# Decoder layer with product-key experts on one core: two running sums of expert rows for each token tile

## The chip, the cores and the metric

One Trainium2 chip, one of its cores. The metric is the device time of one execution in microseconds, as the median of several runs. The engines are named as in the profile: PE is TensorE, DVE is VectorE, ACT is ScalarE, POOL is GpSimd, SP is SyncE.

## The reference, cut to what matters

A decoder layer over eight sequences ("batches") of 512 tokens of 512 features, all in float32: causal self-attention, cross-attention to 120 context tokens, and a feed-forward part, each followed by a residual and a layer norm. The feed-forward part is a gated MLP plus a mixture of single-row experts. For every token, four heads pick 8 experts each out of 8192:

```python
down = down_embed[indices]
up = up_embed[indices]
w = jnp.einsum('btd,bthkd->bthk', hidden_states, down)
w = jax.nn.silu(w) * jax.nn.softmax(scores, axis=-1)
experts_states = jnp.einsum('bthk,bthkd->btd', w, up)
mlp = jax.nn.silu(hidden_states @ Wg.T) * (hidden_states @ Wu.T) @ Wd.T
return mlp + experts_states
```

So each token gets the weighted sum of 32 rows of `up_embed`. This sum is what the change touches.

## The kernel before, in words

A batch is four tiles of 128 tokens, tokens on partitions. For each tile there are 32 gathers, one for each of the token's picks: an indirect DMA, issued by POOL (line 1248), brings for all 128 tokens a row of 1024 values, the expert's down row and up row side by side, into one of 16 slots of `rowsG`. 32 gathers a tile make 128 a batch.

The work on them is cut into 16 units a batch, a unit being one head of one tile (8 rows, four units a tile), and each unit into 18 steps of `expert_step`: eight dot products of the down rows with the token (line 1058), the weights by way of an activation on ScalarE (lines 1072 to 1093), and eight additions (line 1105), each of which takes an up row times its weight and adds it to the tile's buffer `y3`. DVE runs these steps in the order in which the program is written. Eight units are done in the MLP stage of their own batch (12 or 13 steps before each of its last twelve products `hidden`). The other eight, of tiles 2 and 3, are deferred into the next batch's attention: the table `PLACES` says how many steps stand at each place there (behind the rotations, behind the maxima, during self-attention, between the residuals). The deferred units of the last batch are summed by PE instead (line 740). In the attention of seven batches out of eight there are thus 64 additions that belong to the batch before.

The order on each engine is the written one; between engines semaphores decide. `link(ins)` marks an instruction of DVE and lets the next wait for its end (semaphore `dve_chain`). The semaphore `rows_used` counts pairs of rows that are used up. It does two things: an even addition waits by it for the odd one before it, and POOL waits by it until a pair of slots of `rowsG` is free before it gathers into them (line 1244 and on). An odd addition waits for the even one before it by `link`. Inside the loop over batches the value that `rows_used` must reach depends on the batch, so a register instruction (line 1104) computes it ahead of the wait; a `link` waits for a constant.

Around the additions stand, on DVE: `rope` (lines 919 to 924, the rotation of queries and keys), `maxima` (line 938), `divide` and `invert_sums` (953 to 964), `residual` (996 and the norm behind it to 989) and `finish` (1114 to 1124), which ends the batch before, just ahead of the routing of the batch at hand. ScalarE's activations for the deferred weights (line 759) stand between its exponentials of the attention scores, in one queue: an activation that waits for its dot products holds up the exponentials behind it.

Of the kernel before, what the change touches and what calls it, by code (L numbers as in the profile page):

```python
# [148 lines left out]
def at(b, per_batch, k):  # L149

    return b * per_batch + k
# [7 lines left out]
def decoder_layer(nc, x_tok, x_feat, ctx_feat, pieces, keys, table, rows, cols, consts, out, NB=B):  # L159
    with ExitStack() as ctx:  # L160
# [54 lines left out]
        hid = [qT[:, 2], qT[:, 3]]  # L215

        diags = qT[:, :, :].rearrange("p c (e k) -> p (c e) k", k=P).rearrange("p (u e) k -> p u e k", u=2)
        rowsG = sb("rowsG", [P, SLOTS, EROW])
        nmax = sb("nmax", [P, TT, 2 * PAIRS, CC])
        nleft = sb("nleft", [P, TT, 2 * PAIRS, CC])  # L220
# [179 lines left out]
        def _(pe):  # L400
# [333 lines left out]
            for q in range(NOW_UNITS, EUNITS):  # L734
                t, h = divmod(q, EH)
                for e in range(TOPK):
                    g = q * TOPK + e
                    pe.wait_ge(row_in[g % SLOTS], at(NB - 1, 16 * (GATHERS // SLOTS), 16 * (g // SLOTS + 1)))
                    pe.wait_ge(diag_ready, (q - NOW_UNITS) * TOPK + e + 1)
                    last = mm(accs[t], lhsT=diags[:, q % 2, e, :], rhs=rowsG[:, g % SLOTS, D:EROW],  # L740
                              start=(h == 0 and e == 0), stop=(h == EH - 1 and e == TOPK - 1))
                    if e % 2 == 1:
                        last.then_inc(rows_used, 1)


        @block.scalar
        def _(act):
# [136 lines left out]
            for q in range(NOW_UNITS, EUNITS):  # L884
                expert_silu(NB - 1, q)
                if q == NOW_UNITS:
                    act.wait_ge(down_done, CHUNKS * NB)
                if q >= NOW_UNITS + 2:
                    act.wait_ge(rows_used, at(NB - 1, GATHERS // 2, (q - 1) * TOPK // 2))
                act.wait_ge(weights_ready, q - NOW_UNITS + 1)  # L890
                for e in range(TOPK):
                    column = q % EH * TOPK + e
                    nc.scalar.activation(diags[:, q % 2, e, :], identf[:, :], ACT.Identity,
                                         scale=gvalid[:, q // EH, column:column + 1]).then_inc(diag_ready, 1)
# [3 lines left out]
        def _(dve):  # L898
# [163 lines left out]
            def expert_step(b, n, sums_here=True):  # L1062
# [31 lines left out]
                elif sums_here:  # L1094
                    e = s - TOPK - 2
                    g = q * TOPK + e
                    e += h * TOPK
                    base = y3[:, t, :]
                    if e == 0 and q < NOW_UNITS:
                        base = x2[:, t, :]  # L1100
                        if earlier(b):
                            dve.wait_ge(out_done[t], at(b, 16, 0))
                    if e % 2 == 0 and e > 0:
                        dve.wait_ge(rows_used, at(b, GATHERS // 2, g // 2))
                    ins = v.scalar_tensor_tensor(out=y3[:, t, :], in0=rowsG[:, g % SLOTS, D:EROW],  # L1105
                                                 scalar=gvalid[:, t, e:e + 1], in1=base, op0=ALU.mult, op1=ALU.add)
                    if e % 2 == 0:
                        link(ins)
                    else:
                        ins.then_inc(rows_used, 1)  # L1110

            def finish(b):

                link(v.tensor_reduce(out=glsum[:, :], in_=glast[:, :, :], axis=AX.X, op=ALU.add))
                dve.wait_ge(rows_used, at(b, GATHERS // 2, GATHERS // 2))
                for t in range(TT):
                    link(v.scalar_tensor_tensor(out=y3[:, t, :], in0=last_up[:, :], scalar=glsum[:, t:t + 1],
                                                in1=y3[:, t, :], op0=ALU.mult, op1=ALU.add))
                    norm_stats(y3[:, t, :], t)
                norm_scale(TT)  # L1120
                for t in range(TT):
                    norm_apply(y3[:, t, :], y3[:, t, :], t).then_inc(out_ready, 1)
# [5 lines left out]
            def add_mlp(b):  # L1128

                dve.wait_ge(down_done, at(b, CHUNKS, CHUNKS))  # L1130
                dve.wait_ge(rows_used, at(b, GATHERS // 2, NOW // 2))
                for t in range(TT):
                    begun = t * EH < NOW_UNITS
                    if not begun and earlier(b):
                        dve.wait_ge(out_done[t], at(b, 16, 0))
                    v.tensor_tensor(y3[:, t, :], y3[:, t, :] if begun else x2[:, t, :], accs[t],
                                    ALU.add).then_inc(acc_taken, 1)
                dve.wait_ge(acc_taken, at(b, TT, TT))
# [87 lines left out]
            for n in range(NOW_STEPS + PLACES[START], EUNITS * STEPS):  # L1226
                expert_step(NB - 1, n, sums_here=False)
            for t in range(NOW_UNITS // EH, TT):
                dve.wait_ge(rows_used, at(NB - 1, GATHERS // 2, (t + 1) * SEL // 2))
                link(v.tensor_tensor(y3[:, t, :], y3[:, t, :], accs[t], ALU.add))  # L1230
            finish(NB - 1)

# [2 lines left out]
        def _(pool):  # L1235
            g = nc.gpsimd

            def gather(b, n):

                t, e = divmod(n, SEL)  # L1240
                if n % 2 == 0:

                    if n >= SLOTS or earlier(b):
                        pool.wait_ge(rows_used, at(b, GATHERS // 2, (n - SLOTS) // 2 + 1))
                    if e == 0:
                        pool.wait_ge(idx_ready, at(b, TT, t + 1))
                    pool.sem_inc(pool_gate, 1)
# [112 lines left out]
```

## Time and profile before

| | |
|---|---|
| median of 3 runs | 3492.22 us (3490.51 to 3496.76) |
| the profiled execution, its own time | 3491.45 us |
| its span in the trace | 3489.7 us |
| granted TensorE clock, mean | 0.946 |
| busy: PE, DVE, POOL, ACT | 92%, 79%, 38%, 18% |
| additions of line 1105 | 960 |
| dot products of line 1058 | 1024, mean 728 ns |

A batch in the steady state has these stretches (from the one that begins at 1503 us): the end of the batch before and the routing to about 1564, where DVE has no gap; the MLP from 1564 to 1688; rotations and maxima to about 1762; self-attention to 1808; the first output projection and norm; cross-attention; the second norm, which ends near 1927. Busy shares are means over all of them. "Chain" is the list of pieces that set the end, followed back from the last instruction. In it a piece is cut where the next begins, so that a piece's start may lie behind the instruction's own start in the timeline by the time that both overlap.

### The profile page before, as it was taken

To read this page: it belongs to the slowest core of one execution; us is meant where nothing else is said; L and a number is where in the kernel's file an instruction comes from. 1 tells how busy PE (TensorE), PEld (TensorE's weight loads), DVE (VectorE), ACT (ScalarE), POOL (GpSimd) and SP (SyncE) were. 2 spreads that over 40 slices of the span, in tenths; PEclk is the share of its full clock that TensorE was granted. 3 is DMA by queue.
4 is the path that set the end of the run, shared out by engine and by line. 5 is a ranking of instruction groups with operands and counts; after the bars stand their busy time and mean duration, and the time that the engine had idled before them with its cause. 6 is when DMAs were issued, how large, how long until landed. Compare 5 with 4: busy or idle time off the path is not lost.

```text
span 3489.7 us, 48105 instructions
## 1 busy us (share of the span) xinstructions
PE 3204.6 (92%) x16128; PEld 1812.7 (52%) x16128; DVE 2749.7 (79%) x7327; ACT 629.3 (18%) x1033; POOL 1331.7 (38%) x1189
## 2 busy tenths in 40 slices
PE   7999999899999999899998999989989899898995
PEld 4664457544465435754456444564446644475432
DVE  4249886898868988699886998869887798878975
ACT  1321022200221013210132101321012200122011
POOL 3004542146422554126541264403634046331564
PEclk9999998999999999899998999989999899989998
DMA  4116643266423664137542474415734157332654
GB/s 148 40 38 195 223 134 113 79 193 224 127 90 117 194 210 122 60 118 227 184 122 75 132 261 139 126 63 164 264 128 130 55 179 254 120 116 77 190 164 123
DMA packets 214520, 498.61 MB, mean 143 GB/s; under 512 B 90000, under 2 KB 91408, under 8 KB 212208
## 3 DMA queue, kind: packets, MB, share of 16 engines
q0 software_dynamic: 150016, 281.21, 26.5%
q1 hardware_dynamic: 64240, 214.08, 17.7%
q8 instruction: 141, 2.31, 0.3%
q14 instruction: 123, 1.01, 0.1%
HBM read 734.14 MB, written 8.39 MB: 213 GB/s over the span
## 4 chain that ended last, share of the span: by engine, by line
PE 63%; DVE 28%; issue 3%; DMA 2%; ACT 2%; POOL 1%; SPq 0%; DVEq 0%; ACTq 0%; POOLq 0%
PE S L667 10%; PE OM L656 9%; PE T L656 8%; DVE y L1105 5%; PE T L412 4%; PE OM L419 4%; PE S L478 3%; DVE rowsG L1058 3%; PE OM L597 3%; DVE top1i L1013 3%; PE S L531 2%; PE OM L625 2%; PE T L625 2%; PE T L597 2%; PE S L473 2%
## 5 line engine op out<-in xcount | busy, mean ns | idle before, releaser
L1248 POOL DMA_INDIRECT rowsG<-table_dram,idx x1024 | 1130.3, 1104 | 1305.4 <-DVE y L1105 856.8
L1058 DVE CUSTOM_DVE_ANT_0 rowsG<-rowsG,x 128x512 f32<-128x512 f32 x1024 | 698.6, 728 | 85.5 <-DMA rowsG<-table_dram,idx 50.7
L1105 DVE SCALAR_TENSOR_TENSOR y<-rowsG,gvalid,y 128x512 f32<-128x512 f32 x944 | 715.2, 758 | 25.4
L667 PE MATMUL S<-ring,qT 128*128 128x512 f32 x1024 | 463.9, 596 | 33.4 <-DVE qT L1144 32.6
L656 PE MATMUL T<-actT,ring 128*128 128x512 f32 x1024 | 450.7, 593 | 0.0
L656 PE MATMUL OM<-actT,ring 128*128 128x512 f32 x1024 | 449.9, 592 | 0.0
L667 PEld LDWEIGHTS S<-ring,qT 128*128 128x128 f32 x1024 | 191.5, 190 | 291.2 <-issue 230.0
L656 PEld LDWEIGHTS OM<-actT,ring 128*128 128x128 f32 x1024 | 194.6, 190 | 244.9 <-issue 244.9
L656 PEld LDWEIGHTS T<-actT,ring 128*128 128x128 f32 x1024 | 193.9, 190 | 242.0 <-issue 241.1
L412 PE MATMUL T<-xT,ring 128*128 128x512 f32 x512 | 245.5, 630 | 14.6 <-DMA ring<-pieces_dram 14.6
L938 DVE TENSOR_REDUCE nmax<-S 128x2 f32<-128x1024 f32 (+3 forms) x256 | 196.0, 818 | 34.5 <-PE S L491 31.0
L1255 POOL DMA_DIRECT2D out_dram<-y x32 | 18.9, 592 | 462.5 <-DVE y L989 459.7
L478 PE MATMUL S<-kT,qT 32*128 32x384 f32 (+3 forms) x1024 | 138.9, 510 | 60.8 <-DVE kT L924 36.2
L412 PEld LDWEIGHTS T<-xT,ring 128*128 128x128 f32 x512 | 101.4, 204 | 131.1 <-issue 122.6
L1280 POOL TENSOR_TENSOR xres<-xres,bo_all 128x512 f32<-128x512 f32 x32 | 40.5, 1266 | 297.8 <-PE S L607 297.8
L625 PE MATMUL OM<-actT,ring 128*128 128x128 f32 (+1 forms) x768 | 123.5, 314 | 22.0 <-ACT actT L749 22.0
L419 PE MATMUL OM<-ring,xT 128*128 128x256 f32 x512 | 133.0, 409 | 0.0
L597 PE MATMUL OM<-ring,xT 128*128 128x256 f32 x512 | 123.3, 398 | 7.6 <-DVE xT L964 7.6
L774 ACT ACTIVATE actT<-S 128x1024 f32<-128x1024 f32 (+2 forms) x128 | 110.4, 915 | 98.6 <-PE S L537 78.5
L625 PEld LDWEIGHTS OM<-actT,ring 128*128 128x128 f32 x768 | 108.2, 191 | 36.2 <-ACT actT L749 29.6
L874 ACT ACTIVATE qT<-OM 128x512 f32<-128x512 f32 x64 | 38.2, 597 | 491.4 <-PE OM L656 491.4
L874 ACT ACTIVATE qT<-T 128x512 f32<-128x512 f32 x64 | 38.2, 597 | 486.7 <-PE T L656 486.7
(179 smaller groups left out, 4278.3 us busy)
## 6 DMA issues: line engine op xcount, KB each, us to landing
ring<-pieces_dram SPq DMA_DIRECT2D x336, 512.0 KB, 4.5
rot<-actT SPq DMA_DIRECT2D x128, 128.0 KB, 2.1
rowsG<-table_dram,idx POOLq DMA_INDIRECT x1024, 4.7
xT<-x_feat_dram SPq DMA_DIRECT2D x8, 1024.0 KB, 8.6
xres<-x_tok_dram SPq DMA_DIRECT2D x8, 1024.0 KB, 11.9
out_dram<-y POOLq DMA_DIRECT2D x32, 256.0 KB, 2.7
ctxT<-ctx_feat_dram SPq DMA_DIRECT2D x8, 240.0 KB, 12.5
bo_all<-rows_dram SPq DMA_DIRECT2D x2, 256.0 KB, 5.5
```

The costliest lines, as they stand in the source:

```text
L412: last = mm(dst, lhsT=w[:, c, (j % 2) * P:(j % 2 + 1) * P], rhs=rhs[:, c, :], start=(c == 0), stop=(c == CC - 1))
L419: last = mm(dst[:, h * 256:(h + 1) * 256], lhsT=lhs[:, c, :], rhs=w[:, c, :], start=(c == 0), stop=(c == CC - 1))
L478: mm(bank[:, lo:hi], lhsT=qT[r:r + 32, c, t * P:(t + 1) * P], rhs=kT[r:r + 32, c, 0:(t + 1) * P], start=(lo == 0), stop=False)
L597: last = mm(dst[:, h * 256:(h + 1) * 256], lhsT=attnT[:, c, n % TT * P:(n % TT + 1) * P], rhs=w[:, c, :], start=(c == 0), stop=(c == CC - 1))
L625: last = mm(dst[:, columns], lhsT=w[:, c, (j % 2) * P:(j % 2 + 1) * P], rhs=rhs[:, c, columns], start=(c == 0), stop=(c == CC - 1))
L656: last = mm(gu_banks[k % 2][side], lhsT=w[:, c, (k % 2) * P:(k % 2 + 1) * P], rhs=actT[:, c, :], start=(c == 0), stop=(c == CC - 1))
L667: last = mm(accs[t], lhsT=hid[k % 2][:, t * P:(t + 1) * P], rhs=w, start=(k == 0), stop=(k == CHUNKS - 1))
L774: nc.scalar.activation(probs[d % 2][0:keys_, h, :, 0:width], S[h][0:keys_, :, 0:width], ACT.Exp).then_inc(p_ready, 1)
L938: v.tensor_reduce(out=nmax[:, t, 2 * h:2 * h + 2, c], in_=S[h][:, :, lo:hi], axis=AX.X, op=ALU.max, negate=True).then_inc(nmax_ready, 1)
L1058: return v.tensor_tensor_reduce(out=rowsG[:, g % SLOTS, 0:D], in0=rowsG[:, g % SLOTS, 0:D], in1=x2[:, t, :], scale=1.0, scalar=0.0, op0=AL ...
L1105: ins = v.scalar_tensor_tensor(out=y3[:, t, :], in0=rowsG[:, g % SLOTS, D:EROW], scalar=gvalid[:, t, e:e + 1], in1=base, op0=ALU.mult, op1 ...
L1248: g.indirect_dma_start(out=rowsG[:, n % SLOTS, :], out_offset=None, in_=table, in_offset=bass.IndirectOffsetOnAxis(ap=idx[:, t, e:e + 1], ...
```

## The change

A second buffer `y3odd` (128x512) is added. Even rows of a tile are summed in `y3`, odd rows in `y3odd`; the tile's first odd row is written by a scaling instead of an addition. Each addition waits by `rows_used` only until all rows up to the last but one are done. At the tile's end one addition of the two buffers follows, which waits for the last row and for which the next instruction waits. `rows_used` now counts single rows, so all that waited by it has twice the value, and PE signals each of its products in the last batch's sums.

```diff
+        y3odd = sb("y3odd", [P, D])
...
-                    if e % 2 == 1:
-                        last.then_inc(rows_used, 1)
+                    last.then_inc(rows_used, 1)
...
-                    act.wait_ge(rows_used, at(NB - 1, GATHERS // 2, (q - 1) * TOPK // 2))
+                    act.wait_ge(rows_used, at(NB - 1, GATHERS, (q - 1) * TOPK))
...
-                    base = y3[:, t, :]
-                    if e == 0 and q < NOW_UNITS:
-                        base = x2[:, t, :]
-                        if earlier(b):
-                            dve.wait_ge(out_done[t], at(b, 16, 0))
-                    if e % 2 == 0 and e > 0:
-                        dve.wait_ge(rows_used, at(b, GATHERS // 2, g // 2))
-                    ins = v.scalar_tensor_tensor(out=y3[:, t, :], in0=rowsG[:, g % SLOTS, D:EROW],
-                                                 scalar=gvalid[:, t, e:e + 1], in1=base, op0=ALU.mult, op1=ALU.add)
-                    if e % 2 == 0:
-                        link(ins)
+                    first_of_tile = h == 0 and e < 2
+                    if first_of_tile and e == 0 and q < NOW_UNITS and earlier(b):
+                        dve.wait_ge(out_done[t], at(b, 16, 0))
+                    if not first_of_tile:
+                        dve.wait_ge(rows_used, at(b, GATHERS, g - 1))
+                    row, weight = rowsG[:, g % SLOTS, D:EROW], gvalid[:, t, e:e + 1]
+                    if first_of_tile and e == 1:
+                        v.tensor_scalar(y3odd[:, :], row, weight, None, ALU.mult).then_inc(rows_used, 1)
                     else:
-                        ins.then_inc(rows_used, 1)
+                        dst = y3[:, t, :] if e % 2 == 0 else y3odd[:, :]
+                        base = x2[:, t, :] if first_of_tile and q < NOW_UNITS else dst
+                        v.scalar_tensor_tensor(out=dst, in0=row, scalar=weight, in1=base, op0=ALU.mult,
+                                               op1=ALU.add).then_inc(rows_used, 1)
+                    if e == EH * TOPK - 1:
+                        dve.wait_ge(rows_used, at(b, GATHERS, g + 1))
+                        link(v.tensor_tensor(y3[:, t, :], y3[:, t, :], y3odd[:, :], ALU.add))
...
-                        pool.wait_ge(rows_used, at(b, GATHERS // 2, (n - SLOTS) // 2 + 1))
+                        pool.wait_ge(rows_used, at(b, GATHERS, n - SLOTS + 2))
```

DVE, self-attention, the end of the last unit of tile 2 (the last two of its eight additions, then the first dot product of the next unit). `rowsG` are the gathered rows, `gvalid` the weights, `dots` the dot products. Before:

```order
L1104 REGISTER_ALU
L1105 SCALAR_TENSOR_TENSOR y3<-rowsG,gvalid,y3 128x512 [waits rows_used]
L1105 SCALAR_TENSOR_TENSOR y3<-rowsG,gvalid,y3 128x512 [waits dve_chain]
L1058 ISA rowsG,dots<-rowsG,x2 128x512 [waits row_in2]
L1058 ISA dots 128x1
L1058 ISA rowsG,dots<-rowsG,x2 128x512 [waits row_in3]
```

The same place in the changed program:

```order
L1102 REGISTER_ALU
L1109 SCALAR_TENSOR_TENSOR y3<-rowsG,gvalid,y3 128x512 [waits rows_used]
L1102 REGISTER_ALU
L1109 SCALAR_TENSOR_TENSOR y3odd<-rowsG,gvalid,y3odd 128x512 [waits rows_used]
L1113 TENSOR_TENSOR y3<-y3,y3odd 128x512 [waits rows_used]
L1058 ISA rowsG,dots<-rowsG,x2 128x512 [waits row_in2,dve_chain]
L1058 ISA dots 128x1
```

The additions go to two buffers in turn, each has a register instruction ahead of it, and between the last one and the first dot product stands the addition of the buffers, for which the dot product waits.

DVE, the end of the second norm: the last three rows of tile 3, then `finish` (`glsum`, then `last_up` times it added to `y3`, then the norm's statistics). Before:

```order
L989 TENSOR_SCALAR x2<-x2,mv,rstd 128x512 [waits dve_chain]
L1105 SCALAR_TENSOR_TENSOR y3<-rowsG,gvalid,y3 128x512
L1104 REGISTER_ALU
L1105 SCALAR_TENSOR_TENSOR y3<-rowsG,gvalid,y3 128x512 [waits rows_used]
L1105 SCALAR_TENSOR_TENSOR y3<-rowsG,gvalid,y3 128x512 [waits dve_chain]
L1114 TENSOR_REDUCE glsum<-glast 128x4
L1115 REGISTER_ALU [waits dve_chain]
L1117 SCALAR_TENSOR_TENSOR y3<-last_up,glsum,y3 128x512 [waits rows_used]
```

The same place in the changed program:

```order
L1102 REGISTER_ALU
L1109 SCALAR_TENSOR_TENSOR y3odd<-rowsG,gvalid,y3odd 128x512 [waits rows_used]
L1102 REGISTER_ALU
L1109 SCALAR_TENSOR_TENSOR y3<-rowsG,gvalid,y3 128x512 [waits rows_used]
L1102 REGISTER_ALU
L1109 SCALAR_TENSOR_TENSOR y3odd<-rowsG,gvalid,y3odd 128x512 [waits rows_used]
L1113 TENSOR_TENSOR y3<-y3,y3odd 128x512 [waits rows_used]
L1117 TENSOR_REDUCE glsum<-glast 128x4 [waits dve_chain]
L1120 SCALAR_TENSOR_TENSOR y3<-last_up,glsum,y3 128x512 [waits rows_used,dve_chain]
```

The addition of the buffers stands between the last row and `glsum`, which now waits for it although it doesn't read it.

## Rows read from the trace of the kernel before

**Rows 1.** Page, part 1: busy us, share of the span, instructions.

```profile
PE 3204.6 (92%) x16128; PEld 1812.7 (52%) x16128; DVE 2749.7 (79%) x7327; ACT 629.3 (18%) x1033; POOL 1331.7 (38%) x1189
```

**Rows 2.** Page, part 4: the chain that ended last, by engine, by line.

```profile
PE 63%; DVE 28%; issue 3%; DMA 2%; ACT 2%; POOL 1%; SPq 0%; DVEq 0%; ACTq 0%; POOLq 0%
PE S L667 10%; PE OM L656 9%; PE T L656 8%; DVE y L1105 5%; PE T L412 4%; PE OM L419 4%; PE S L478 3%; DVE rowsG L1058 3%; PE OM L597 3%; DVE top1i L1013 3%; PE S L531 2%; PE OM L625 2%; PE T L625 2%; PE T L597 2%; PE S L473 2%
```

**Rows 3.** Waits, TensorE for VectorE: us in total, times, longest us.

```profile
PE S L584 <- DVE vp L957: 37.0, 16, 3.9
...
PE S L478 <- DVE kT L924: 36.2, 7, 5.3
...
PE S L667 <- DVE qT L1144: 32.6, 22, 1.6
```

**Rows 4.** By line, VectorE: shapes, count | busy us, mean ns | idle before.

```profile
L1105 DVE SCALAR_TENSOR_TENSOR y<-rowsG,gvalid,y 128x512 f32<-128x512 f32 x944 | 715.2, 758 | 25.4
...
L924 DVE TENSOR_TENSOR qT<-qT,rot 128x512 f32<-128x512 f32 x32 | 22.1, 692 | 3.3
...
L989 DVE TENSOR_SCALAR x<-x,mv,rstd 128x512 f32<-128x512 f32 x32 | 17.5, 546 | 1.2
```

**Rows 5.** Chain, 1771 to 1796 (self-attention): start us, us, what.

```profile
1771.24 0.10 ACT act_out L759
...
1772.38 0.76 DVE y L1105
...
1777.90 0.75 DVE y L1105
...
1790.60 0.75 DVE y L1105
...
1795.58 0.04 ACT act_out L759
```

**Rows 6.** Timeline, VectorE and ScalarE: start, us, instruction [idle before, releaser].

```profile
1718.09 0.69 DVE L924 TENSOR_TENSOR qT<-qT,rot 128x512 f32<-128x512 f32 x1
1718.70 1.28 DVE L938 TENSOR_REDUCE nmax<-S 128x2 f32<-128x512 f32 x2
...
1778.57 0.69 DVE L1058 CUSTOM_DVE_ANT_0 rowsG<-rowsG,x 128x512 f32<-128x512 f32 x1
...
1795.58 0.21 ACT L759 ACTIVATE act_out<-act_in 128x8 f32<-128x8 f32 x1 [4.02 <-DVE act_in L1073]
```

**Rows 7.** Chain, 1716 to 1718 (rotations).

```profile
1716.42 0.76 DVE y L1105
...
1717.21 0.04 DVEq L919
...
1717.30 0.70 DVE rot L920
```

**Rows 8.** Chain, 1885 to 1896 (cross-attention).

```profile
1885.52 0.76 DVE y L1105
...
1895.21 0.90 PE S L584 x3
```

**Rows 9.** Chain, the end of the second norm in two batches.

```profile
1504.14 0.75 DVE y L1105
...
1921.13 0.76 DVE y L1105
...
1921.92 0.70 DVE x L996
...
1927.40 0.75 DVE y L1105
```

**Rows 10.** MLP stage: us, busy PE, PEld, DVE, ACT, POOL, clock, DMA, GB/s; timeline.

```profile
1564.00:1688.00 124.00, 123.42 (x287) 54.55 (x288) 107.00 (x260) 8.50 (x20) 76.24 (x67) 1.00 0.71 235
...
1679.08 0.69 DVE L1144 TENSOR_TENSOR qT<-qT,OM 128x512 f32<-128x512 f32 x1 [2.56 <-ACT qT L874]
```

**Rows 11.** Timeline, VectorE, line 989 in the first norm.

```profile
1827.92 1.50 DVE L989 TENSOR_SCALAR xres<-xres,mv,rstd 128x512 f32<-128x512 f32 x1
```

More of the change, by code:

```diff
@@ L1097, in expert_step @@
                     e += h * TOPK
-                    base = y3[:, t, :]
-                    if e == 0 and q < NOW_UNITS:
-                        base = x2[:, t, :]
-                        if earlier(b):
-                            dve.wait_ge(out_done[t], at(b, 16, 0))
-                    if e % 2 == 0 and e > 0:
-                        dve.wait_ge(rows_used, at(b, GATHERS // 2, g // 2))
-                    ins = v.scalar_tensor_tensor(out=y3[:, t, :], in0=rowsG[:, g % SLOTS, D:EROW],
-                                                 scalar=gvalid[:, t, e:e + 1], in1=base, op0=ALU.mult, op1=ALU.add)
-                    if e % 2 == 0:
-                        link(ins)
-                    else:
-                        ins.then_inc(rows_used, 1)
+                    first_of_tile = h == 0 and e < 2
[6 more added lines that the diff above has]
+                        v.tensor_scalar(y3odd[:, :], row, weight, None, ALU.mult).then_inc(rows_used, 1)
+                    else:
+                        dst = y3[:, t, :] if e % 2 == 0 else y3odd[:, :]
[5 more added lines that the diff above has]
+                        link(v.tensor_tensor(y3[:, t, :], y3[:, t, :], y3odd[:, :], ALU.add))
             def finish(b):
                 link(v.tensor_reduce(out=glsum[:, :], in_=glast[:, :, :], axis=AX.X, op=ALU.add))
-                dve.wait_ge(rows_used, at(b, GATHERS // 2, GATHERS // 2))
+                dve.wait_ge(rows_used, at(b, GATHERS, GATHERS))
                 for t in range(TT):
@@ L1130, in add_mlp @@
                 dve.wait_ge(down_done, at(b, CHUNKS, CHUNKS))
-                dve.wait_ge(rows_used, at(b, GATHERS // 2, NOW // 2))
+                dve.wait_ge(rows_used, at(b, GATHERS, NOW))
                 for t in range(TT):
@@ L1228, in _ @@
             for t in range(NOW_UNITS // EH, TT):
-                dve.wait_ge(rows_used, at(NB - 1, GATHERS // 2, (t + 1) * SEL // 2))
+                dve.wait_ge(rows_used, at(NB - 1, GATHERS, (t + 1) * SEL))
                 link(v.tensor_tensor(y3[:, t, :], y3[:, t, :], accs[t], ALU.add))
```

## The prediction, made before the changed kernel ran

> **What bounds the kernel now.** I read the busy shares first, then the chain that ended last, then TensorE's waits, then VectorE's instructions by line, and only then single stretches. TensorE is busy 92% of the span and VectorE 79% [rows 1], so neither alone is the bound: the chain of waits alternates, 63% TensorE and 28% VectorE, with 5% of the span on the row additions of line 1105 [rows 2]. TensorE waits for VectorE in the attention stages and at the products of the MLP [rows 3]. What is to be seen is that VectorE sets the end in pieces, and that only additions lying in those pieces can give time back.
>
> There are 960 row additions, 944 of them in one group of 758 ns each [rows 4]. Each waits for the one before, since all of a tile go into one buffer. In the unit at 1772.38, the eighth addition starts at 1777.90: seven steps in 5.52 us, or 0.79 us from start to start [rows 5]. The next instruction, a dot product that depends on no addition, starts at 1778.57, 0.67 us after the last addition and 0.08 us before its end [rows 6]. So an addition holds up a dependent successor 0.79 us and an independent one 0.67 us. That is no peculiarity of the dot: the addition of the rotation that begins at 1718.09 lasts 0.69 us, and the maximum behind it begins 0.61 us later [rows 6].
>
> **What the change does to one step.** With two sums, the addition of row e depends on row e-2, which ended long before: at 0.67 us a step, row e-2 ends 0.6 us before row e can begin. I take 0.67 us for the new step, so 0.12 us saved. The trace has no two independent additions of this form back to back, so the bounds are 0.61 us (the rotation's step) and 0.79 us (nothing gained).
>
> **Added.** At the end of a tile the two sums are added. This is a 128x512 addition from SBUF, as line 924 at 692 ns [rows 4]. It depends on the last row (0.12 us more than today's successor) and its own successor waits for it (0.69 and 0.03 us, the gap between additions of 0.76 us that start 0.79 us apart [rows 5]). Sum: 0.12 + 0.72 = 0.84 us a tile. 30 tiles are summed on VectorE (four in each of eight batches, less the two that TensorE sums at the end). One addition a tile becomes a plain scaling, at 546 ns for that form in line 989 instead of 758 [rows 4]; in the deferred tiles both lie outside the pieces counted below, so I take nothing; if both lay on the path it would be 14 x 0.21 = 3 us more off. A register instruction now stands before nearly every addition; it takes 40 ns [rows 7] and is issued while the addition before it still runs, so I count nothing. Uncovered it would cost 0.09 us, since that is how much later line 920 starts than a chained addition would (0.88 against 0.79 us [rows 7]). The releases of gather slots come as before, in pairs and a little earlier. TensorE's final sum signals every product instead of every second; semaphore updates ride on the products, nothing.
>
> **Where it counts.** In the MLP stage TensorE is busy 123.42 of 124 us [rows 10] and VectorE waits 2.56 us for ScalarE near its end [rows 10]. The 512 additions of rows handled there and their 16 tile ends are hidden both ways: gain 0. Were that cover gone, the lighter VectorE would only gain.
>
> What remains are the 64 additions a batch that are deferred into the next batch's attention, in seven batches. On the chain in the batch from 1503 to 1927, which repeats every 423.26 us (1504.14 to 1927.40 [rows 9]), I find:
> - Self-attention: two units of eight additions between ScalarE's exponential at 1771.24 and its next hold at 1795.58, where ScalarE had waited 4.02 us for VectorE [rows 5, 6]. 14 steps, 14 x 0.12 = 1.68 us off; the second unit ends tile 2, so 0.84 on. ScalarE's 4.02 us leave room for all of it.
> - Cross-attention: one unit, 1885.52, ahead of the products at 1895.21 [rows 8]. 7 x 0.12 = 0.84 us off.
> - The second norm: the last unit, between the residuals. Five steps from addition to addition and one from an even addition to the residual (1921.13 to 1921.92, 0.79 us [rows 9], now 0.67): 6 x 0.12 = 0.72 off. It ends tile 3 right ahead of line 1114: 0.84 on.
> - Rotations: one step, 0.12, and the one from the even addition at 1716.42 to line 920 at 1717.30, 0.88 us against 0.67, so 0.21 [rows 7]. The longer gap is the wait for the addition, after which the register instruction still has to run. 0.33 off.
>
> Off: 1.68 + 0.84 + 0.72 + 0.33 = 3.57 us a batch. On: 2 x 0.84 = 1.68. Net 1.89, times seven 13.2 us. Against this execution's own 3491.45 us (span 3489.7): 3478.2. The median of the three runs (3492.22) is 0.8 us above that execution, so 3479.
>
> **A rule against it.** Rows 5 and 6 show a successor starting 0.12 us sooner when it waits for nothing. The Trainium skill, VectorE: DVE Perf Modes, section "The DRAIN you can't avoid", says that the pipeline is flushed after every operation and that eight copies took equally long with a semaphore after each and with one at the end; it advises fewer operations, not fewer semaphores. By that rule the steps stay at 0.79 and only the tile ends remain, which is rival 1. By the rows the sum above stands.
>
> **The rivals.**
> 1. Slower: the step stays at 0.79 us. For it: no row has this form twice without a wait, and it reads two tiles and a per-partition scalar. Against it: its overlap with dots. Place: all 28 steps a batch and the one to line 920; price: a tile end then costs 0.72, so 14 x 0.72 = 10.1, less 7 x 0.09 for the rotation's register wait, +9.5 us, so 3502. With s saved a step, a batch has 29 s + 0.09 off and 2 x (0.72 + s) on; they cancel at s = 0.05, a step of 0.74 us, and above that this rival decides. At a step of 0.76 the sum is +0.5 a batch, 3496.
> 2. No change: VectorE is faster but another takes over in self-attention and at the rotations. TensorE is busy in most of those stretches and the chain goes back to it at both ends. Then 1.68 - 0.84 and 0.33 are lost, 0.72 a batch is left, -5 us: 3487. Collisions may do the same: line 989 took 1.50 us once and 0.546 in the mean [rows 4, 11]; I read this as GpSimd working beside it. One more such a batch on the path costs 7 us.
> 3. Larger gain: the step falls to 0.61 us, as the rotation's. 29 x 0.18 + 0.09 - 2 x 0.90 = 3.5 a batch, -25 us: 3468. Only the addition's own length (758 against 692 ns) speaks against it.
>
> **Chances.** Forecast 0.57 (its own range 3472 to 3485), rival 1 0.14 with its weaker form, rival 2 0.22, rival 3 0.07. The most this kernel's measurement can tell from no change is 0.2%, 7 us, so the borders are 3485 and 3499. Faster: forecast, rival 3 and the lower edge of rival 2, less the forecast's upper edge: 0.64. Same: most of rival 2 and the weak form of rival 1: 0.21. Slower: the strong rival 1, and collisions: 0.15. The range goes from 3469, just short of rival 3, to 3498, short of the strong rival 1.
>
> **What would show it.** The right step: additions of eight in a row starting 0.67 us apart, so a unit of 4.7 us from its first start to its last instead of 5.5; at 0.79 rival 1 holds. The tile end: an addition of 0.69 us that starts 0.79 after the last row. The place: the period of a batch falls from 423.3 to 421.4 us, while the MLP stage stays as long as it was. If the steps fall to 0.67 and the period does not, rival 2 is right, and the waits of TensorE and ScalarE for VectorE in rows 3 and 6 show where it went. What would make the prediction wrong outright is an addition that waits for the one before although nothing in its operands asks for it.

## The result, and the profile after

The changed kernel takes 3463.41 us (median of four runs, 3459.91 to 3466.36), against 3492.96 us for the kernel before in the same comparison. The ratio is 0.9914, with a 95% interval from 0.9897 to 0.9931: 29.5 us less, where 13 were forecast. The prediction was wrong: its range ended at 3469. The direction was right, the size was not. One execution in the whole record (of before_plus2, below) was slow, 5309.92 us at a mean granted clock of 0.552, and the medians don't hang on it.

The page after, parts 1 and 4 (they answer to [rows 1, 2]):

```profile
PE 3187.1 (92%) x16128; PEld 1805.6 (52%) x16128; DVE 2695.6 (78%) x7357; ACT 629.3 (18%) x1033; POOL 1324.7 (38%) x1189
PE 62%; DVE 27%; issue 6%; DMA 2%; ACT 2%; SPq 1%; POOL 0%; DVEq 0%; ACTq 0%; POOLq 0%
```

Two things changed. VectorE is busy 54.1 us less, in 30 more instructions. TensorE is busy 17.5 us less too, though it runs the same 16,128 products, and nothing in the change touches a product. The second number is where the forecast went wrong.

VectorE's own instructions came out as forecast. The groups by line (busy us, mean ns of one | idle before) answer to [rows 4]:

```profile
L1109 DVE SCALAR_TENSOR_TENSOR y<-rowsG,gvalid,y 128x512 f32<-128x512 f32 x464 | 345.7, 745 | 2.0 <-issue 2.0
L1109 DVE SCALAR_TENSOR_TENSOR y3odd<-rowsG,gvalid,y3odd 128x512 f32<-128x512 f32 x450 | 344.1, 765 | 0.0
L1113 DVE TENSOR_TENSOR y<-y,y3odd 128x512 f32<-128x512 f32 x30 | 20.8, 692 | 1.0
```

The timeline of VectorE in the self-attention of the batch that begins at 1505.74 (start, us, instruction) answers to [rows 5, 6]. These are the start of a unit of eight, and the end of tile 2:

```profile
1761.38 0.75 DVE L1109 SCALAR_TENSOR_TENSOR y<-rowsG,gvalid,y 128x512 f32<-128x512 f32 x1
1762.05 0.74 DVE L1109 SCALAR_TENSOR_TENSOR y3odd<-rowsG,gvalid,y3odd 128x512 f32<-128x512 f32 x1
1762.71 0.74 DVE L1109 SCALAR_TENSOR_TENSOR y<-rowsG,gvalid,y 128x512 f32<-128x512 f32 x1
...
1777.88 0.74 DVE L1109 SCALAR_TENSOR_TENSOR y3odd<-rowsG,gvalid,y3odd 128x512 f32<-128x512 f32 x1
1778.65 0.69 DVE L1113 TENSOR_TENSOR y<-y,y3odd 128x512 f32<-128x512 f32 x1
1779.38 0.69 DVE L1058 CUSTOM_DVE_ANT_0 rowsG<-rowsG,x 128x512 f32<-128x512 f32 x1
```

The steps are 0.67 and 0.66 us, against 0.79 before. The merging addition starts 0.77 us after the last row, and its own successor 0.73 us after it. The forecast had said 0.67, 0.79 and 0.72.

The batches are another matter. The next two fences show each batch of the loop from its first routing instruction to that of the next batch: length, busy us with instruction counts, granted clock of TensorE, DMA share, GB/s. First one batch of before, and the sum over the seven; then four of after, and the sum:

```profile
1516.23:1939.48 423.25, 392.86 (x2001) 223.56 (x2001) 349.70 (x923) 76.00 (x122) 166.06 (x149) 0.95 0.46 147
...
sum 2962.35, PE 2753.23 PEld 1568.15 DVE 2443.60 ACT 535.75 POOL 1149.30; mean PE 393.32 PEld 224.02 DVE 349.09 ACT 76.54 POOL 164.19
```

```profile
667.96:1085.57 417.61, 388.01 (x2001) 221.57 (x2000) 341.76 (x928) 76.00 (x121) 164.11 (x149) 0.96 0.46 149
1085.57:1505.74 420.17, 391.19 (x2001) 222.91 (x2000) 342.13 (x928) 76.01 (x121) 163.53 (x149) 0.95 0.45 146
...
2343.92:2765.10 421.18, 392.23 (x2001) 223.80 (x2000) 341.75 (x928) 75.92 (x121) 163.87 (x149) 0.95 0.46 148
2765.10:3183.56 418.46, 389.05 (x2001) 221.87 (x2000) 340.70 (x927) 76.02 (x121) 163.70 (x149) 0.96 0.47 151
...
sum 2933.44, PE 2732.49 PEld 1559.76 DVE 2393.03 ACT 536.10 POOL 1144.29; mean PE 390.36 PEld 222.82 DVE 341.86 ACT 76.58 POOL 163.47
```

Before, six of seven batches take 423.19 to 423.32 us. After, they spread from 417.61 to 421.18, although all run the same instructions and VectorE is busy 341.8 us both in the shortest and in the longest. What differs is TensorE: 388.01 against 392.23 us busy, for the same 2001 products. Over seven batches the time fell by 28.9 us and TensorE's busy time by 20.7. (The two profiled spans are only 25.1 us apart: the stretch ahead of the first routing happened to be 3.2 us longer in after. Its profiled execution, 3466.36 us, is the slowest of its four.)

Products take longer where the granted clock is low. The cross-attention of before shows it, first by windows (columns as above), then by TensorE's timeline, with the same kind of group of 32 products in the one window and in the other:

```profile
1838.00:1852.00 14.00, 13.31 (x118) 12.52 (x117) 5.95 (x11) 3.35 (x5) 6.25 (x7) 1.00 0.33 101
1852.00:1869.00 17.00, 17.00 (x112) 15.48 (x111) 8.38 (x9) 0.00 (x0) 0.96 (x1) 0.53 0.22 81
...
1848.45 2.79 PE L473 MATMUL S<-k2T,qT 32*128 32x120 f32 x32
...
1855.79 5.08 PE L473 MATMUL S<-k2T,qT 32*128 32x120 f32 x32
```

At a granted clock of 1.00 (2.4 GHz) the 32 products take 2.79 us, at 0.53 (nearly all at 1.2 GHz) 5.08, and TensorE is busy all 17 us. Adding up the stretches at the lower clock in the trace, a batch of before has 44.3 us of them, one of after 34.1 to 44.3 us, 37.5 in the mean. A stretch that vanished lies in the self-attention, behind the hold that my prediction described [rows 6]. Windows and TensorE's timeline of before, then of after at the same place in the work:

```profile
1790.00:1797.00 7.00, 5.04 (x76) 2.34 (x73) 6.88 (x22) 2.50 (x5) 5.62 (x5) 1.00 0.74 215
1797.00:1804.00 7.00, 7.00 (x48) 2.81 (x44) 6.63 (x13) 3.11 (x4) 3.27 (x4) 0.59 0.49 149
...
1796.82 0.40 PE L525 MATMUL S<-nmaxT,pick 32*128 32x128 bf16 x4 [1.96 <-ACT actT L774]
```

```profile
1785.00:1792.00 7.00, 7.00 (x95) 3.74 (x99) 6.86 (x16) 4.31 (x6) 3.42 (x4) 1.00 0.49 148
...
1784.93 0.39 PE L526 MATMUL S<-nmaxT,pick 32*128 32x128 bf16 x4 [1.08 <-ACT actT L774]
```

In before TensorE stood still for 1.96 us of the first window, waiting for ScalarE, which waited for VectorE; then the clock fell and in the next 7 us it got through 48 products. In after the wait was 1.08 us, the clock stayed at 1.00, and 95 products were done in 7 us. That the shorter wait kept the clock up is not shown by this pair; the experiments (not_tile2) speak against it. This part of the batch, from the score maxima to the inversion of the sums, fell from 53.68 to 50.67 us, where the forecast had 0.84.

### The profile page after: what moved, and what is told of

It is laid out like the page before. It is cut to its first block, busy times and chain, and to the rows that moved or that the text cites. A ratio compares the mean times of both kernels' runs of the same rounds, so it can differ in the third digit from the quotient of the medians.

```text
span 3464.6 us, 48528 instructions
## 1 busy us (share of the span) xinstructions
PE 3187.1 (92%) x16128; PEld 1805.6 (52%) x16128; DVE 2695.6 (78%) x7357; ACT 629.3 (18%) x1033; POOL 1324.7 (38%) x1189
## 4 chain that ended last, share of the span: by engine, by line
PE 62%; DVE 27%; issue 6%; DMA 2%; ACT 2%; SPq 1%; POOL 0%; DVEq 0%; ACTq 0%; POOLq 0%
PE S L668 11%; PE OM L657 10%; PE T L657 9%; DVE rowsG L1058 4%; PE OM L420 4%; PE T L413 3%; PE S L479 3%; PE OM L598 3%; DVE top1i L1013 2%; PE OM L626 2%; PE S L532 2%; PE T L626 2%; PE T L598 2%; PE S L474 2%; DVE y3odd L1109 2%
## 5 line engine op out<-in xcount | busy, mean ns | idle before, releaser
L1109 DVE SCALAR_TENSOR_TENSOR y<-rowsG,gvalid,y 128x512 f32<-128x512 f32 x464 | 345.7, 745 | 2.0 <-issue 2.0
L1109 DVE SCALAR_TENSOR_TENSOR y3odd<-rowsG,gvalid,y3odd 128x512 f32<-128x512 f32 x450 | 344.1, 765 | 0.0
L938 DVE TENSOR_REDUCE nmax<-S 128x2 f32<-128x1024 f32 (+3 forms) x256 | 195.9, 818 | 39.3 <-PE S L492 37.5
```

The lines of the kernel that those rows point to most:

```text
L938: v.tensor_reduce(out=nmax[:, t, 2 * h:2 * h + 2, c], in_=S[h][:, :, lo:hi], axis=AX.X, op=ALU.max, negate=True).then_inc(nmax_ready, 1)
L1109: v.scalar_tensor_tensor(out=dst, in0=row, scalar=weight, in1=base, op0=ALU.mult, op1=ALU.add).then_inc(rows_used, 1)
```

## The experiments

Two theories stood against each other. **The sum theory**: the forecast's working is complete in kind, each edit counts with its own time on the path, seven times, and the missing 16 us are in a step that I mis-sized. **The clock theory**: an edit counts with its own time, and beside it changes when TensorE waits, so where and how long it then runs at its lower clock; that adds or takes some us a batch, with no relation to the edit's size.

Some expectations name a third, the step theory: the clock theory with the guess that a batch takes one of a few preferred lengths, so that an edit costs nothing or a whole step.

All kernels ran beside the kernel before. The table gives, per batch of the profiled execution (mean of seven): what the sum says of the edit, the period (the length of a batch), the time at the lower clock and TensorE's busy time. The last column is explained below it. The median is of all executions, the columns from the period on are of one, and for some kernels that one is far from the median: 3496.71 us for fill8, the fastest of its six, 3480.26 for slow2, the fastest of its twelve, and 3474.26 for slow1.

| kernel | median us | ratio, 95% | sum, us a batch | period | lower clock | TensorE busy | at equal clock |
|---|---|---|---|---|---|---|---|
| before | 3492 to 3493 | 1 | 0 | 423.19 | 44.3 | 393.3 | 0 |
| after | 3463.41 | 0.9914 [0.9897, 0.9931] | -1.89 | 419.06 | 37.5 | 390.4 | -1.95 |
| self_only | 3492.05 | 1.0000 [0.9991, 1.0009] | -0.84 | 423.18 | 46.7 | 393.4 | -0.80 |
| not_tile2 | 3469.38 | 0.9936 [0.9923, 0.9949] | -1.05 | 419.61 | 34.6 | 389.7 | -0.46 |
| fill8 | 3511.35 | 1.0056 [1.0044, 1.0068] | 0 | 423.70 | 41.9 | 393.6 | +1.29 |
| slow2 | 3488.49 | 0.9991 [0.9983, 1.0000] | -0.56 | 421.62 | 37.0 | 391.1 | +0.77 |
| before_plus1 | 3489.58 | 0.9989 [0.9980, 0.9998] | +0.72 | 421.93 | 38.5 | 390.8 | +0.61 |
| before_plus2 | 3496.88 | 1.0006 [0.9997, 1.0015] | +1.44 | 423.38 | 40.4 | 391.5 | +1.44 |
| after_plus1 | 3477.34 | 0.9947 [0.9930, 0.9965] | -1.17 | 420.17 | 37.0 | 390.5 | -0.68 |
| merge_late | 3449.52 | 0.9883 [0.9868, 0.9897] | -2.73 | 416.33 | 34.1 | 388.6 | -3.58 |
| one_sum | 3474.58 | 0.9952 [0.9939, 0.9966] | 0 | 419.87 | 37.5 | 390.1 | -1.14 |
| no_merge | 3460.25 | 0.9912 [0.9899, 0.9924] | -3.57 | 418.65 | 39.0 | 391.1 | -2.83 |
| after_plus2 | 3475.15 | 0.9960 [0.9947, 0.9974] | -0.45 | 419.80 | 37.0 | 390.8 | -1.05 |
| slow1 | 3467.84 | 0.9932 [0.9916, 0.9947] | -1.28 | 420.24 | 38.0 | 391.1 | -0.92 |

The last column comes from a straight-line fit over the 98 batches of the 14 kernels: one slope for the time at the lower clock, and one constant a kernel. The slope is 0.32 us of period for each us at the lower clock, and the fit leaves 0.45 us (rms). The column is the kernel's constant less that of before: what its edit does where the clock is the same. Each constant is uncertain by 0.3 us, and the column misses the sum by 0.8 us (rms over the kernels but before and after), so it orders the kernels and does not weigh an edit to a tenth. The expectations of the last four runs call this line the clock relation.

The mean clocks of the executions show the same without a trace. For 162 executions the time and the mean granted clock are on record, 63 of before and 99 of the others. Among executions of the same kernel the time grows by 0.34 us for each us at the lower clock (worked out from the mean clock and the span; correlation 0.91). Before spends 374 us at the lower clock in the mean of its executions, after 320, one_sum 338, self_only 389, fill8 399, merge_late 312.

**Parts of the change.** Two sums only in the last two units of tile 2, the ones that run in the self-attention (self_only), and two sums in all tiles but tile 2 (not_tile2). The diff is against after; the waits count every row, as there.

```diff
+SPLIT = (10, 11)          # not_tile2: all units but 8 to 11
...
+                    two = q in SPLIT
...
-                    if not first_of_tile:
-                        dve.wait_ge(rows_used, at(b, GATHERS, g - 1))
+                    if e > (1 if two else 0):
+                        dve.wait_ge(rows_used, at(b, GATHERS, g - 1 if two else g))
...
-                        dst = y3[:, t, :] if e % 2 == 0 else y3odd[:, :]
+                        dst = y3odd[:, :] if e % 2 == 1 and two else y3[:, t, :]
```

> Two sums only in the two self-attention units of tile 2 (units 10 and 11), with their tile end; all other units in one chain. Clock theory: the two units save 14 x 0.12 us and pay 0.84 for the tile end, about 1 us a batch, and as in the changed kernel the granted TensorE clock no longer falls to its lower level behind ScalarE's hold of 4.02 us, which the two traces show as 17.1 against 14.4 us from that hold to the inversion of the sums; of these 2.7 us about 1 needs the third unit's two sums, so 1.7 stay. Sum 2.7 us a batch, 16 to 20 us faster than the kernel before. Rival (VectorE's time alone): 7 x 0.9 = 6 us faster, the rest of the gain would need the third unit.

> Two sums everywhere but in tile 2, whose four units stay in one chain. Clock theory: ScalarE's hold stays at 4.0 us, the clock falls behind it as before, and what VectorE saves in the third self-attention unit is hidden behind TensorE at its lower clock. Cross-attention 0.84 off, the second norm about 0 net: 0.8 us a batch, 5 to 6 us faster than before. Rival (VectorE's time alone): the third unit gives 7 x 0.12 and 0.21 for its scaling, 1.05 more a batch, 13 us faster.

self_only gained nothing, though its self-attention is 2.46 us shorter (51.22 us). The time came back in the two stages behind it and in the cross-attention, with more time at the lower clock (46.7 us) than in any other profiled execution. not_tile2 gained 24 us, most of the whole. My clock theory, as I had it then, put the gain in one place, the hold in self-attention, and both runs went against that. The sum theory missed both as well: self_only should have been 6 us faster, and not_tile2 7 us by the table or 13 by the expectation. What stays of the clock theory is that the place isn't fixed.

not_tile2 also shows the clock's price in one place, and that TensorE's wait doesn't decide it. Windows from the end of ScalarE's hold in self-attention to the inversion of the sums, in its third, fourth and fifth batch (columns as above):

```profile
1368.38:1383.84 15.46, 14.19 (x148) 8.76 (x148) 14.16 (x43) 7.24 (x13) 10.21 (x9) 0.89 0.49 138
1787.07:1801.58 14.51, 12.61 (x148) 8.34 (x148) 14.17 (x43) 7.85 (x15) 9.36 (x8) 1.00 0.56 161
2205.01:2222.10 17.09, 15.81 (x148) 9.28 (x148) 14.16 (x44) 7.35 (x13) 11.35 (x10) 0.80 0.59 171
```

TensorE's wait behind the hold is 1.93 or 1.94 us in all of them, as in before. Yet the same 148 products keep it busy for 12.61 us at a granted clock of 1.00, for 14.19 at 0.89 and for 15.81 at 0.80, VectorE's busy time is the same, and the stretch takes 14.51, 15.46 and 17.09 us.

**Work for TensorE in its wait** (fill8): eight bfloat16 products in TensorE's wait behind the hold.

```diff
+                if d == 10 and earlier(b):
+                    for _ in range(8):
+                        mm(T[:, 0], lhsT=identb[:, :], rhs=nmaxT[:, :], start=True, stop=True)
```

> The kernel before with eight extra TensorE products (bfloat16, 128x512, into a bank that nobody reads) at the tenth self-attention step of each loop batch, where TensorE sat idle 1.96 us behind ScalarE's hold. The sums are as before. Clock theory: with work in the gap the clock stays at its upper level, and the 2.7 us from the hold to the inversion shrink until VectorE binds there (about 12.7 us a unit against 11.5 with two sums): 1 to 2 us a batch, 7 to 14 us faster, although only work was added. Rival (VectorE's time alone): no change, or slower by up to 7 x 0.3 us if the products reach past the gap.

It missed in sign: the median is 18 us slower. Where the filler stands the theory held: in the profiled execution the clock stayed at its upper level from the hold to the inversion, and that stretch took 15.77 us instead of 17.09. But the stage right behind it, which before runs at the upper clock, had 3.4 us or more at the lower one and became 1.5 us longer. That execution is the fastest of the six, at a mean clock of 0.948; the other five have 0.940 to 0.945, and where they lost more is not on record.

**Giving the gain back** (slow2, slow1): one or two additions behind the end of tile 2, for 1.33 and 0.61 us.

```diff
+                        if t == 2:
+                            link(v.tensor_tensor(y3odd[:, :], last_up[:, :], x2[:, t, :], ALU.add))   # slow2 only
+                            v.tensor_tensor(y3odd[:, :], last_up[:, :], x2[:, t, :], ALU.add)
```

> The changed kernel with two extra 128x512 additions on VectorE behind the end of tile 2 (0.72 + 0.61 = 1.33 us), results unused. Clock theory: TensorE's idle gap behind ScalarE's hold grows from 1.1 to 2.4 us, more than the 1.96 of the kernel before, the clock falls again, and the stage costs 1.33 + 2.7 us more a batch: +28 us, back to about 3491. Rival (VectorE's time alone): 7 x 1.33 = +9 us, 3472.

> After with one more 128x512 addition behind tile 2's end, 0.61 us in the self-attention. Sum alone: 3463 + 4.3 = 3468 us. Clock relation: edit -1.28 us against before, so a batch is 421.9 us at 44 us of lower clock, 420.8 at 41, 418.7 at 34, each within 1 us; total between 3463 and 3488 us.

slow2 lost 25 us where its work is worth 9.3, near the clock theory's 3491, but not in its way: TensorE's wait is 2.42 us in all seven batches of the profiled execution, and behind the hold three of them take 17.09 us, one 15.51 and three 14.4 to 14.5, as after does with its shorter wait. slow1 lost 4.4 us, as the sum has it; but its seven batches run from 417.36 to 423.58 us, so this one agreement says little.

**More work in one plain place.** Dependent 128x512 additions in the last step of a batch, where nothing hides them: one or two in before, the same in after.

```diff
                 link(v.tensor_reduce(out=glsum[:, :], in_=glast[:, :, :], axis=AX.X, op=ALU.add))
+                for _ in range(1):          # 2 in before_plus2 and after_plus2
+                    link(v.tensor_tensor(zsum, last_up[:, :], last_down[:, :], ALU.add))
```

> The kernel before with one more dependent 128x512 addition on VectorE in each batch's finish (result unused), 0.72 us in a stretch where VectorE sets the end. Step theory (new): the low stretches of TensorE's granted clock fall at other places in the batch when the batch's length changes, so the length of a batch takes preferred values (423.3 us in six of seven batches of before and in fill8, 419.8 in the changed kernel) and a small change of work either vanishes or costs a whole step of about 3.4 us a batch. Then this costs 0 or about 24 us, not between. Sum theory (the prediction's): 8 x 0.72 = +5.8 us.

> The kernel before with two more dependent additions in finish, 1.44 us a batch. Step theory: 0 or +24 us. Sum theory: 8 x 1.44 = +11.6 us, 3504.6.

> The changed kernel with the same one more addition in finish. Step theory: its batches lie between 417.6 and 421.2 us, held less tightly, so the cost is 0 to 24 us and need not be 5.8; the granted clock's low time differs from that of the changed kernel. Sum theory: 3463 + 5.8 = 3469.

> After with two more dependent 128x512 additions in the final step of each batch (1.44 us on the path). Sum alone: 3463 + 11.6 = 3475 us. Clock relation: edit -0.45 us against before, so a batch is 422.8 us at 44 us of lower clock, 421.7 at 41, 419.5 at 34, each within 1 us; total between 3466 and 3490 us by how many batches have which.

In their own stage they cost what they should: it takes 11.42, 12.14 and 12.87 us with none, one and two, 0.72 each. Yet before_plus1, with 5.8 us more work, is 3.6 us faster than before (ratio 0.9980 to 0.9998), and the second addition costs 7.3 where the first gave time back. In after the first costs 14 us and the second nothing that the intervals can tell, so that after_plus2, at 3475.15 us, is where the sum has it (3475) and after_plus1 is 8 us above its 3469. The sum theory has no answer to before_plus1. The step theory missed too: -3.6 and +14 us are neither nothing nor a step of 24. The batches of before_plus1 show it, columns as above:

```profile
673.83:1097.14 423.31, 391.51 (x2002) 223.07 (x2001) 348.46 (x924) 76.03 (x121) 165.77 (x149) 0.95 0.46 147
1097.14:1517.21 420.07, 388.18 (x2002) 220.92 (x2001) 349.61 (x925) 76.00 (x121) 165.41 (x149) 0.96 0.46 146
...
2360.05:2783.31 423.26, 391.50 (x2002) 223.07 (x2001) 350.40 (x925) 76.03 (x121) 164.64 (x149) 0.95 0.46 148
2783.31:3203.42 420.11, 388.07 (x2002) 220.94 (x2001) 348.64 (x925) 76.01 (x121) 164.94 (x149) 0.96 0.47 151
```

Within one execution, batches with the same instructions are 3.2 us apart, and TensorE's busy time 3.3 us. The long ones have 40.9 us at the lower clock, the short ones 34.1. In these rows only TensorE's busy times and its clock go with the length.

**The counting alone** (one_sum): every row signals and every addition waits for the row before by a register, as after counts, but there is one sum and no tile end. The diff is against before.

```diff
+SPLIT = ()
...
-                    if e % 2 == 0 and e > 0:
-                        dve.wait_ge(rows_used, at(b, GATHERS // 2, g // 2))
...
-                    if e % 2 == 0:
-                        link(ins)
-                    else:
-                        ins.then_inc(rows_used, 1)
...
+                    if e > (1 if two else 0):
+                        dve.wait_ge(rows_used, at(b, GATHERS, g - 1 if two else g))
```

> Before with the counting of after: every row tells that it was used and every addition waits for the row before it, one running sum, no tile ends. If the doubled register and semaphore instructions cost nothing, step 0.79 us as before. Sum alone: 3493 us. Clock relation (a batch lasts 423.2 us, plus what the edit adds on the path, plus 0.32 us for each us at the lower clock above or below the 44.3 us of before, within 1 us): 423.2 us per batch with 44 us at the lower clock, 3489 to 3497 us. If counting costs 0.05 us a step, a batch is 2 to 3 us longer and the steps show 0.84 us.

A surprise: 17.6 us faster than before, without a second sum. The steps are as before (a unit of eight takes 6.26 to 6.28 us), so the registers cost nothing. But an even addition of before is followed by a wait for its own end, whatever comes next; in one_sum the wait stands only ahead of the next addition. The first row of each pair is the addition, the second the score maximum behind it, which reads nothing of it. VectorE's timeline in before, then in one_sum:

```profile
1745.95 0.75 DVE L1105 SCALAR_TENSOR_TENSOR y<-rowsG,gvalid,y 128x512 f32<-128x512 f32 x1
1746.82 1.29 DVE L938 TENSOR_REDUCE nmax<-S 128x2 f32<-128x512 f32 x2
```

```profile
1737.38 0.75 DVE L1111 SCALAR_TENSOR_TENSOR y<-rowsG,gvalid,y 128x512 f32<-128x512 f32 x1
1738.06 1.28 DVE L939 TENSOR_REDUCE nmax<-S 128x2 f32<-128x512 f32 x2
```

0.87 us became 0.68. The stage from the last rotation to the end of the maxima fell from 25.57 to 25.04 us, one rotation from 5.79 to 5.67, and two stages at the end of the batch lost 0.1 each: 0.86 in all, of the 1.14 in the last column. The other 2.2 us a batch go with 6.8 us less at the lower clock. After has the same 37.5 us there, so two sums and tile ends can be priced against one_sum without a fit: 419.87 to 419.06, or 0.81 us a batch. And self_only, which is one_sum with two sums in two units more, is slower by 17 us (ratios 1.0000 and 0.9952).

**Without the tile ends** (no_merge), which leaves the odd rows of tiles 2 and 3 out of the output, and **with tile 2's end moved** (merge_late): a second buffer for the odd sum, and the merging addition of tile 2 behind the first maximum of the cross-attention, where VectorE waits for TensorE.

```diff
-                    if e == EH * TOPK - 1:
+                    if e == EH * TOPK - 1 and t < 2:        # no_merge; "and t != 2" in merge_late
...
+                    if c == 0 and not first:                # merge_late, in the cross-attention's maxima
+                        v.tensor_tensor(y3[:, 2, :], y3[:, 2, :], y3odd[:, 0, :], ALU.add).then_inc(merged, 1)
```

> After without the tile ends of tiles 2 and 3 of all batches but their odd sums are thrown away (that part of the result is missing). Two tile ends per batch of 0.84 us go from the path. Sum alone: after less 7 x 1.68 = 11.8 us, 3452 us. Clock relation: edit -3.57 us against before, so a batch is 419.6 us at 44 us of lower clock, 418.6 at 41, 416.4 at 34, each within 1 us; the total may lie anywhere from 3436 to 3468 us and need not be 11.8 below after, but each batch holds to its own time at the lower clock.

> The changed kernel with a buffer of odd rows for each of two tiles and the addition of tile 2's sums moved from self-attention to the first maxima of cross-attention, where VectorE waits 7.8 us for TensorE; the result is the same. Sum theory: 0.84 us a batch off the path, 5.9 us faster than the changed kernel, 3457. Step theory: the same or a step either way (3440 to 3465), the time follows where the clock is low.

no_merge gained 3.2 us on after, which the intervals can't tell from nothing, where the sum has 11.8: five of its batches have 40.9 us at the lower clock, more than after's mean. merge_late gained 13.9 us, where the sum has 5.9, and is the fastest kernel of the study: 3449.52 us, 43.7 below before. Each of its last six batches takes 416.37 to 416.46 us, with 34.1 us at the lower clock. Its page, part 1, and two rows of VectorE's timeline:

```profile
PE 3165.0 (92%) x16128; PEld 1796.2 (52%) x16128; DVE 2692.6 (78%) x7357; ACT 629.1 (18%) x1033; POOL 1326.0 (39%) x1189
...
1828.71 0.68 DVE L1184 TENSOR_TENSOR y<-y,y3odd 128x512 f32<-128x512 f32 x1
1829.68 1.16 DVE L934 TENSOR_REDUCE nmax<-T 128x8 f32<-128x960 f32 x1 [0.29 <-PE T L489]
```

The moved addition is free: the maximum behind it still waits 0.29 us for TensorE.

**The clock relation under test.** Before the last four runs (one_sum, no_merge, after_plus2, slow1) it was on record with a tolerance of 1 us. Given each batch's own time at the lower clock, 15 of their 28 batches kept it and all came within 1.4 us; the mean error is 0.8 us. The sum alone is off by 2.5 us in the mean from before's period, by 1.9 if the three kernels made from after are reckoned from after's. So the relation is better than the sum, and not good to its tolerance. The medians decide less: the sum's 3475 and 3468 were met by after_plus2 and slow1, its 3493 and 3452 missed by 18 and 8 us, and of the relation's totals one_sum missed the only narrow one (3489 to 3497), while the other three were 24 us wide or more. The seven misses of one_sum have their cause in the wait just shown. For the four long batches of no_merge I have none.

## Why the prediction was wrong, by its own steps

- **The step, 0.79 to 0.67 us**: right, 0.66. An addition waits only for what it names. In a unit of eight one_sum and after differ only in the buffers and in which row an addition waits for, and the step is 0.79 against 0.66 us. The Trainium skill, VectorE: DVE Perf Modes, section "The DRAIN you can't avoid", says that a semaphore between operations costs nothing extra; that doesn't hold for these additions. The same section adds that a next operation which is not held starts earlier, and with that the 0.66 us agree; the forecast weighed only the first half.
- **The tile end, 0.84 us**: right. The time from a tile's last addition to its successor went from 0.67 to 0.77 + 0.73 = 1.50 us, 0.83 more.
- **MLP, gain 0**: right, 104.68 and 104.80 us. One piece just ahead of it, from the fourth to the fifth product, gave 0.39 us a batch (10.58 to 10.20) that I had covered with TensorE's work.
- **Cross-attention, 0.84**: right where the clock is the same: 22.13 us became 21.2 in four batches of seven, 0.9 less. In the other three it is 22.7, with a stretch at the lower clock.
- **Second norm, 0.72 off and 0.84 on**: the pieces up to the last residual fell by 0.50 us, and the one from there to line 1114 rose by 0.59, which is 0.84 for the tile end less about 0.25 for its steps. The net, +0.09, is near the forecast +0.12.
- **Self-attention, 1.68 off and 0.84 on**: right as far as VectorE's path goes. From the first unit's weights to the end of ScalarE's hold it went from 24.2 to 23.34 us, 0.87 less. Behind the hold came 2.67 us more, from 17.09 to 14.42, for the products at the full clock.
- **Rotations, 0.33**: too narrow. The wait behind an even addition was seen at line 920 only [rows 7]; it also stood ahead of the score maxima. And it doesn't need a second sum to go.
- **"Net 1.89, times seven"**: this is the step that failed. It carried TensorE's products over from before at the length they had there, half-speed stretches included, and so put a change of the clock at nothing, without a reason. Of the 28.9 us that seven batches lost, 15 go by the fit with 6.8 us a batch less at the lower clock, and 13.7 remain for the edit. By the mean clocks of the executions, 54 us less at the lower clock, at 0.34 each, are an estimated 18 of the 29.5 us, and 11 remain. The forecast for the edit was 13.2. TensorE's busy time fell by 20.7 us, which I take as the most that the clock can have given.
- **The match of 1.89 with 1.95 us a batch at equal clock** is luck in part, since two terms behind it missed in opposite ways. The waits behind even additions, which the forecast took at two places for 0.33 us together, are worth 1.14 by the fit for one_sum, and 0.86 in the stages where they were found. The two sums and their ends are worth 0.81 on top of that, where the forecast's other 27 steps less two tile ends make 27 x 0.12 - 1.68 = 1.56.

That the number came close to rival 3 (3468 for a step of 0.61) is no merit of it: the step never fell below 0.66. Rival 1 fell with the step, and rival 2 with the self-attention: what VectorE saved there was not taken over by another engine.

The Trainium skill, TensorE: Matmul & The Clock Gate, section "HAM oscillation — how this bites in real kernels", reckons the loss as the throttled time by one half. For the 47.6 us that after runs less at the lower clock that is 23.8 us; the rows have 20.7 in TensorE's busy time and 15 by the fit. The 20.7 us are near the rule, the 15 are not. That a part of these products lies beside VectorE's work would explain it, but wasn't tried by itself.

Open is what sets where the clock falls. The length of one wait of TensorE does not (not_tile2, slow2). I can't say from an edit which stretches it will move, and neither self_only nor fill8 went as I thought. The fit describes the batches; it forecasts a kernel only once its time at the lower clock is known.

What the change is worth by itself is also less clear than its ratio says: the counting alone brought 17.6 of the 29.5 us, and the two sums and their ends the remaining 12. Most of the gain of the counting alone is the clock's again.

## What to carry to other kernels

Add up TensorE's busy time over the same products in both traces before explaining a gain by the edit: where it differs, the clock moved, and a sum of instruction times can't be right to better than that. In a kernel whose TensorE is busy 92% and falls to its lower clock in places, give a range for it (here from 3.3 us a batch less to 0.8 more, by the fit) beside the range for the edit. Put a wait ahead of the instruction that needs the result, not behind the one that makes it, and move work that nobody waits for into a place where its engine waits anyway.

## What the runs showed of the hardware that I had not expected

- An independent 128x512 scalar_tensor_tensor in fp32 starts 0.66 us after another although each lasts 0.74; a dependent one 0.79, whether the wait counts additions or stands on a register. Behind an even addition with its own wait the next instruction starts after 0.87 us, without it after 0.68.
- 0.72 us more VectorE work a batch made the kernel 3.6 us faster, and batches with the same instructions in one execution lie 3.2 us apart, TensorE's busy time 3.3 us.
- The same 148 products of one stage, behind the same wait of 1.93 or 1.94 us, took 12.61, 14.19 or 15.81 us of TensorE's time in different batches of one execution, at a granted clock of 1.00, 0.89 and 0.80 (not_tile2).
- In several kernels the periods fall together: most batches of before, self_only, fill8 and before_plus2 lie at 423.2 to 423.4 us, those of one_sum at 419.7 to 420.0, those of merge_late at 416.4 to 416.5. In after, not_tile2, slow1, slow2 and after_plus1 they spread over 2.8 to 6.2 us. I have no cause for either.
